# Issuing the gate product of the first expert stage one step ahead of the up product

**Trace summary.** How to read it: one execution, slowest core, us unless ns; L and a number is a source line. 1 busy time by engine, 2 the same in 40 slices (tenths; PEclk the granted TensorE clock), 3 DMA queues, 4 the chain that set the end, 5 groups by cost and what they waited for, 6 DMA issues and landing times.

```text
span 1536.6 us, 22268 instructions
## 1 busy us (share of the span) xinstructions
PE 1259.9 (82%) x8010; PEld 641.6 (42%) x8010; DVE 1133.0 (74%) x2049; ACT 1124.1 (73%) x1604; POOL 350.9 (23%) x434
## 2 busy tenths in 40 slices
PE   5699999876777677777777787788999988787996
PEld 3244444441111111111111145556767776565774
DVE  8888886467697797966669556668756576876898
ACT  4277777667999989999999733455565666877885
POOL 2500003440000000001000034445455465521000
PEclk9599999996888878887788897989999999999998
DMA  5300100013000000100000120013222234000111
GB/s 194 103 23 24 44 24 3 1 38 114 6 16 21 1 21 7 31 21 1 21 1 0 32 114 0 1 24 95 91 96 97 83 102 154 21 31 32 42 49 55
DMA packets 41086, 70.47 MB, mean 46 GB/s; under 512 B 6416, under 2 KB 14864, under 8 KB 40208
## 3 DMA queue, kind: packets, MB, share of 16 engines
q1 hardware_dynamic: 40976, 69.05, 14.3%
HBM read 59.26 MB, written 9.76 MB: 45 GB/s over the span
## 4 chain that ended last, share of the span: by engine, by line
PE 38%; DVE 22%; ACT 18%; issue 12%; POOL 6%; DMA 2%; SPq 1%; POOLq 0%; ACTq 0%; DVEq 0%
ACT SHARED L1134 11%; DVE SHARED L1170 6%; PE PS L823 5%; PE PS L1048 4%; PE PS L1035 3%; PE PS L787 3%; PE PS L645 2%; PE PS L2035 2%; PE PS L2037 2%; PE PS L2036 2%; POOL SHARED L2068 2%; PE PS L1349 2%; PE PS L2044 2%; PE PS L2041 2%; PE PS L712 2%
## 5 line engine op out<-in xcount | busy, mean ns | idle before, releaser
L1134 ACT ACTIVATE SHARED<-PS 128x1536 f32<-128x1536 f32 (+1 forms) x346 | 458.5, 1431 | 36.6 <-PE PS L1035 35.4
L1035 PE MATMUL PS<-QS,KS 48*128 48x512 bf16 (+1 forms) x1006 | 236.8, 460 | 125.5 <-ACT SHARED L1134 119.5
L1170 DVE TENSOR_TENSOR SHARED<-SHARED 128x1536 f32<-128x1536 f32 (+1 forms) x170 | 276.6, 1702 | 45.8 <-ACT SHARED L1134 45.8
L803 ACT ACTIVATE SHARED<-PS 128x512 f32<-128x512 f32 (+3 forms) x384 | 163.6, 493 | 72.5 <-PE PS L791 64.0
L1035 PEld LDWEIGHTS PS<-QS,KS 48*128 48x128 bf16 (+1 forms) x1006 | 40.5, 99 | 367.8 <-ACT SHARED L1134 337.8
L1048 PE MATMUL PS<-SHARED,Vg 128*16 128x512 f32 x1024 | 157.9, 694 | 5.3 <-DVE SHARED L1170 5.2
L2035 PE MATMUL PS<-ROUNDED 128*128 128x512 f32 x328 | 139.6, 426 | 20.5 <-DVE ROUNDED L2218 15.4
L732 DVE TENSOR_REDUCE NM<-PS 128x2 f32<-128x1024 f32 (+3 forms) x128 | 124.1, 1019 | 13.3 <-PE PS L718 12.6
L2036 PE MATMUL PS<-ROUNDED 128*128 128x512 f32 x328 | 131.6, 401 | 0.0
L2037 PE MATMUL PS<-ROUNDED 128*128 128x512 f32 x328 | 131.3, 400 | 0.0
L478 POOL COPY Vg<-XH 128x256 f32<-128x256 f32 x16 | 9.1, 575 | 482.7 <-PE PS L1048 292.6
(11 more groups left out here) (277 smaller groups left out, 2391.0 us busy)
## 6 DMA issues: line engine op xcount, KB each, us to landing
SHARED<-wx SPq DMA_DIRECT2D x64, 256.0 KB, 3.1
SHARED<-in_moe SPq DMA_DIRECT2D x3, 1600.0 KB, 10.5
SHARED<-wx SPq DMA_DIRECT2D x16, 224.0 KB, 2.9
SHARED<-kx SPq DMA_DIRECT2D x32, 96.0 KB
KS<-kx SPq DMA_DIRECT2D x32, 96.0 KB
SHARED<-wx SPq DMA_DIRECT2D x16, 192.0 KB, 2.9
SHARED<-wx SPq DMA_DIRECT2D x16, 160.0 KB, 2.7
qx<-SHARED SPq DMA_DIRECT2D x16, 128.0 KB, 2.4
```

The costliest lines, as they stand in the source:

```text
L803: act.activation(PB[t % 3][:, h, q0:CH], bank(RING0[n % 3], q0), ACT.Exp, scale=SCORE_SCALE)\
L1035: ins = pe.matmul(bank((v % 2) * GRP + f - a), KS[g % 2][r, h // 2, kt * P:kt * P + P], QS[g % 2][r, h // 2, qh * CH:(qh + 1) * CH], start ...
L1134: act.activation(dst, PS[:, (v % 2) * GRP * CH:((v % 2) * GRP + b - a) * CH], ACT.Exp if second == qh else ACT.Sigmoid, scale=SCORE_SCALE)\
L1170: dve.tensor_tensor(ex_tile(j), ex_tile(j), GR[w % RING][:, 0:(b - a) * CH], ALU.mult)\
```

**Timings so far.**

- measured time, median of 3: 1535.93 us
- profiled execution, its own time: 1538.53 us
- its span: 1536.6 us
- PE busy, whole span: 1259.9 us (82%)
- DVE, ACT, POOL busy, whole span: 1133.0, 1124.1, 350.9 us
- 1020 to 1300 us: PE busy: 255.44 of 280.00 us
- 1020 to 1300 us: DVE, ACT, POOL busy: 201.20, 163.63, 141.91 us
- 1150 to 1160 us: PE busy, granted clock: 10.00 of 10.00 us, 0.97
- 1070 to 1080 us: PE busy, granted clock: 7.74 of 10.00 us, 0.83
- 1030 to 1040 us: PE busy, granted clock: 8.21 of 10.00 us, 0.66
- 100 silus in the stage, first and last start of its rounding: 1029.3 and 1287.5 us

**Reference program.**

```python
combine_w = (one_hot(topk_idx, E) * topk_w[..., None]).sum(1)
g = einsum('th,eih->tei', x, gate_proj)
u = einsum('th,eih->tei', x, up_proj)
act = silu(g) * u
y = einsum('tei,ehi,te->th', act, down_proj, combine_w)
y = y + (silu(x @ shared_gate_w.T) * (x @ shared_up_w.T)) @ shared_down_w.T
```

**Patch.** PE issues the gate product of step `i + 1` ahead of the up product of step `i`, where it issued that of step `i`. Its wait for split weights is for the gate's alone there, and for the up's alone at the up product. On ACT, step `i` now holds the rounding of step `i - 1`, the silu of step `i + 1`, then the work beside; it held the silu of step `i`, the rounding of step `i - 1`, then the work beside. On DVE, where it does the product with the routing weights itself, that of step `i + 1` is issued at the end of step `i`, ahead of the work beside. The waits are the same, by step.

```diff
--- before.py
+++ after.py
@@ -2020,10 +2020,10 @@
             at = slice(k * RP * P, (k + 1) * RP * P)
             pool_split_weights(pool, 5, W5[m, k], raw[:, at], hi[:, at], rest[:, at])
 
-        def pe_split5(pe, c, r, names):
+        def pe_split5(pe, c, r, m):
             k = ORDER5[r] // RP
             if c == 0 and (r == 0 or ORDER5[r - 1] // RP != k):
-                pe.wait_ge(A[5, "w"], max(W5[m, k] for m in names) + 1)
+                pe.wait_ge(A[5, "w"], W5[m, k] + 1)
 
         def pool_rest_of_h(pool, n, c):
             pool.wait_ge(h_ready, edges[n].n_x(c))
@@ -2081,16 +2081,25 @@
                 k = slice(ORDER5[r] * D, ORDER5[r] * D + D)
                 pe_hidden_parts(pe, bank(5), (MDH[:, k], MDL[:, k]), (HD5[i % LAG5], HL5[i % LAG5]),
                                 r == 0, r == R2 - 1, A[5, "h"], i + 1).then_inc(A[5, "dm"], 1)
+
+            def gate(i):
+                c, r = divmod(i, R2)
+                k = slice(ORDER5[r] * P, ORDER5[r] * P + P)
+                if r == 0:
+                    pe.wait_ge(A[5, "htl"], c + 1)
+                pe_split5(pe, c, r, "g")
+                if i >= 2:
+                    pe.wait_ge(A[5, "sg"], i - 1)
+                pe_parts(pe, bank(i % 2), (MGH[:, k], MGL[:, k]), (chunk(hR, c), chunk(HTL[5], c)),
+                         True, True).then_inc(A[5, "gm"], 1)
+            gate(0)
             for i in range(N5):
                 c, r = divmod(i, R2)
                 x = (chunk(hR, c), chunk(HTL[5], c))
                 k = slice(ORDER5[r] * P, ORDER5[r] * P + P)
-                if r == 0:
-                    pe.wait_ge(A[5, "htl"], c + 1)
-                pe_split5(pe, c, r, "gu")
-                if i >= 2:
-                    pe.wait_ge(A[5, "sg"], i - 1)
-                pe_parts(pe, bank(i % 2), (MGH[:, k], MGL[:, k]), x, True, True).then_inc(A[5, "gm"], 1)
+                if i + 1 < N5:
+                    gate(i + 1)
+                pe_split5(pe, c, r, "u")
                 if i == 0:
                     pe.wait_ge(A[5, "sc"], 1)
                 elif i >= 3:
@@ -2158,16 +2167,21 @@
             def out(c):
                 act.wait_ge(A[5, "dm"], R2 * c + R2)
                 act.activation(chunk(OT5, c), bank(5), ACT.Copy).then_inc(A[5, "ot"], 1)
-            for i in range(N5):
-                c, r = divmod(i, R2)
+
+            def gate(i):
                 act.wait_ge(A[5, "gm"], i + 1)
                 if i >= 2 and (i - 2) % R2 < SHARED5:
                     act.wait_ge(A[5, "p"], i - 1)
                 elif i >= 2:
                     act.wait_ge(A[5, "t"], weighted(i - 1))
                 act.activation(SG5[i % 2], bank(i % 2), ACT.Silu).then_inc(A[5, "sg"], 1)
+            gate(0)
+            for i in range(N5):
+                c, r = divmod(i, R2)
                 if i:
                     upper(i - 1)
+                if i + 1 < N5:
+                    gate(i + 1)
                 if c and r == 2:
                     out(c - 1)
                 act_beside_moe5(act, c, r)
@@ -2219,8 +2233,6 @@
                    .then_inc(A[5, "h"], 1)
             for i in range(N5):
                 c, r = divmod(i, R2)
-                if r >= SHARED5 and not gate_on_pool5(c, r):
-                    gate5(dve, i)
                 if i:
                     rest(i - 1)
                 if r >= SHARED5:
@@ -2231,6 +2243,9 @@
                     gate = SG5[i % 2]
                 dve.wait_ge(A[5, "um"], i + 1)
                 dve.tensor_tensor(up_bank5(i), gate, up_bank5(i), ALU.mult).then_inc(A[5, "p"], 1)
+                c1, r1 = divmod(i + 1, R2)
+                if i + 1 < N5 and r1 >= SHARED5 and not gate_on_pool5(c1, r1):
+                    gate5(dve, i + 1)
                 dve_beside_moe5(dve, own, c, r)
             rest(N5 - 1)
 
```

**Forecast.** PE was taken as the limit most of the time, at 2.04 us a step with stops for DVE and silus. Six runs of stops times 1.37 us give 8.2, half taken: 1535.9 - 4.1, about 1532 us, between 1524 and 1538.

**Outcome.** The kernel needs nearly the same time, 0.48% less.

In a fresh comparison of 20 executions each, the changed kernel takes 1528.54 us (median; 1524.91 to 1539.37) and the kernel before 1537.73 us (1532.96 to 1544.47). These medians are 9.2 us apart. The ratio that the comparison gives is 0.9952 with a 95% interval of 0.9938 to 0.9965, so the change wins 0.48%, about 7.4 us (5.4 to 9.5, which holds the 9.2 too).

What follows compares the result with a forecast made beforehand.

Steps and rivals of the forecast that it cites:

- TensorE is the limit most of the time, with every step 2.04 us: Where the change acts: PE limits at 2.04 us a step, stopping for 15.4 us in 15 DVE waits, 5.1 in 4 silu waits.
- the gate's lead shortens VectorE's stops: DVE's product starts right behind the up product, up to 1.37 us nearer to PE; 4.1 us won over six runs of stops.
- the work beside on ScalarE "only slips behind one silu": On ACT the order of silus and roundings stays; only the work beside slips behind one silu; no gain counted.
- the lead is the change and the order a detail: What moves is the gate product, with silu and POOL's product, a step earlier; on ACT only the work beside slips.
- only the first of a run of stops gets shorter: DVE's loop of 1.99 us, hardly under PE's 2.04, stays behind once behind, so later stops close together do not shorten.
- The way to a slower kernel: ACT's work beside, between silu and rounding, delays PE at some ten places by about 0.6 us each: 1542 us, chance of slower 0.12.
- a stretch at the lower granted clock might vanish: Fewer stops may keep the clock up in a stretch like that of 0.83: another 1 us, outside the sum, stretching the range.

**Why the forecast held, and which of its terms was too small.**

The changed kernel took 1528.54 us, inside the forecast range of 1524 to 1538 us. The measured ratio of 0.9952 is 7.4 us; the forecast was 4.1 us. The main cause has two parts that work only together. TensorE's gate product, issued a step ahead, takes some 7 us off TensorE's waits for VectorE (15.4 to 8.1 us in the stage), and ScalarE's order, with the next silu ahead of its work beside, keeps that from coming back as waits for silus. What makes the order matter at the steps that decide is their activation-table loads, two of 1.28 us each: with ScalarE's old order put back at the seven steps that load tables the kernel took 1537.11 us, the time of before (1537.42 us on the same chip), and its stage was 7.97 us longer than in the changed kernel; with the table switches removed from both, the same edit moved the stage by 0.49 us, the other way. That it is the place of the reload, and not only the length of that work, is read from the timeline; work of equal length without loads was not run. The lengths of the stage are of one trace each.

- **That TensorE is the limit most of the time, with every step 2.04 us: not so.** Between the 100 roundings of the kernel before only 6 of 99 distances were 2.0 to 2.1 us; 32 were 1.9 to 2.0 us, the pace of VectorE's product, ScalarE's rounding and VectorE's rest, and 61 were longer.
- **That the gate's lead shortens VectorE's stops: right in mechanism; that the size came near is in part luck.** The step said that POOL's product, 1.31 us, holds VectorE's by up to 1.37 us behind the up product, and that six runs of stops at half of 1.37 us each make 4.1 us. Where no table loads disturb, the change made the stage 4.65 us shorter (249.40 to 244.75), and TensorE's waits for VectorE fell from 15.2 to 8.6 us. With the loads they fell alike, from 15.4 to 8.1 us. But the half was chosen and not worked out, and with the loads the lead wins its 4 us only where no silu stands behind them: with the old order at the seven steps the stage was 0.4 us shorter than before, with loads, and 5.1 us shorter without.
- **That the work beside on ScalarE "only slips behind one silu": the step that failed.** It was entered at no gain, and as the way to a slower kernel. Before, the order was rounding, work beside, load of silu's table, silu, next rounding. After, it is rounding, silu, work beside, next rounding, load. The load of 1.28 us leaves the way to the rounding, and at six of seven such steps the roundings stood 1.28 to 1.44 us closer; behind the last two of the seven the next step gave it back. Seven table loads of silu were in the trace of before and were not priced. The term that was set at zero costs 7.97 us of stage when it is taken away from the changed kernel at these steps. Reckoned the other way, 8.39 us won with loads less 4.65 won without, it is 3.7 us, but part of that is clock: of the two kernels without loads the changed one lost 6.9 us' worth of granted clock in the stage and the other 5.1.
- **That the lead is the change and the order a detail: not so.** The lead with ScalarE's old order took 1539.91 us against 1537.42, since TensorE's waits for silus rose from 5.1 to 20.2 us: a silu wanted a step earlier stood behind work beside, with two loads (10.2 us of the waits) or without any (7.1 us). ScalarE's order without the lead took 1540.03 us, because the silu moved ahead then waits for its gate product and makes the work behind it late.
- **That only the first of a run of stops gets shorter: half right.** The three stops while routing runs were 2.36, 2.26 and 1.75 us, and became 0.85, 1.99 and 0.86. The first fell by 1.51 us and the second by little, as argued, but the third lost 0.89 us too.
- **The way to a slower kernel, that the work beside would hold up the rounding: did not happen.** At these steps the work beside stood ahead of the rounding in the old order as well, with the silu; only the order among them changed.
- **That a stretch at the lower granted clock might vanish: no net gain.** Summing (1 - granted clock) times length over windows of 2 us, the stage loses 8.6 us' worth of clock in both kernels. One drop, at 1147 us before, is gone, and a later one, at 1258 us after, is longer.

The part behind the stage was 1.12 us longer in the changed kernel's trace; over the traces of all eight kernels it varies by 1.6 us, so this is not shown to be the change's.

The Trainium skill, "ScalarE: Activation LUTs", in "What ACT_TABLE_LOAD costs", gives about 1283 ns for a load, whatever the table; every load in these traces shows 1.28 us. The same sentence adds a drain of about 1380 ns to each switch, 2.66 us in all. No such time stands on ScalarE here: in the kernel before a rounding ended at 1141.72 us, the load ran from 1141.74 to 1143.02, and the exp behind it started at 1143.03, so the measured 1.28 us is the price. The same page, in "Table sets: the hidden batching unit", says that cheap functions such as copy and relu are in every set. The traces agree: the rounding, a copy, runs between the exps and the reload of silu's table with no load of its own, and that is what lets it go ahead of the reload.

**What to carry to other kernels.**

Where an engine of activations switches tables beside a pipelined loop, try to put the loop's table-free instruction (a copy, a rounding) between the foreign work and the next function that needs the loop's own table, so that the reload does not stand on the way to it. Giving one engine a lead moves every deadline of its feeders one step forward: look up what each feeder has queued ahead of that result, and move both in one change, as each half alone may gain nothing. When a reordering seems only to shift work on an engine, list the table loads around it and ask which side of them the critical instruction comes to stand on.

**What the runs showed of the hardware that was not expected.**

A stop can cost TensorE more than its own length, but need not. In the changed kernel with seven steps put back, this is TensorE's timeline behind a stop of 1.94 us:

```profile
1131.09 0.50 PE L2035 MATMUL PS<-ROUNDED 128*128 128x512 f32 x1 [1.94 <-ACT KS L2179]
1131.43 0.39 PE L2036 MATMUL PS<-ROUNDED 128*128 128x512 f32 x1
...
1132.74 0.63 PE L2041 MATMUL PS<-ROUNDED 128*128 128x512 f32 x1
1133.17 0.63 PE L2042 MATMUL PS<-ROUNDED 128*128 128x512 f32 x1
1133.60 0.63 PE L2044 MATMUL PS<-ROUNDED 128*128 128x512 f32 x1
```

Its busy time, clock and the rest in windows (length, then busy us of PE, PE's weight loads, DVE, ACT and POOL with their instructions, granted clock, DMA share, GB/s), first of that kernel, then of the changed one at the same steps, where the stop was 1.04 us:

```profile
1132.00:1136.00 4.00, 4.00 (x12) 3.13 (x11) 3.54 (x6) 1.35 (x4) 2.96 (x3) 0.57 0.18 64
```

```profile
1131.00:1135.00 4.00, 3.86 (x17) 3.08 (x18) 2.85 (x6) 2.15 (x5) 3.17 (x3) 1.00 0.28 98
```

Matmuls that came every 0.23 us come every 0.43: the granted clock averages 0.57 in these 4 us, that is, it is at the lower level, 1.2 GHz, for most of them, where the changed kernel's stays at 2.4 GHz and finishes 17 matmuls for 12. By the sum over windows of 2 us the stage with seven steps put back loses 12.0 us' worth of clock, against 8.6 in the changed kernel. So part of what the order saves at these steps is clock, not waiting.

The length of the stop does not decide it alone. In the same kernel a stop of 1.95 us left the clock up:

```profile
1191.44 0.50 PE L2035 MATMUL PS<-ROUNDED 128*128 128x512 f32 x1 [1.95 <-ACT KS L2179]
```

```profile
1191.00:1195.00 4.00, 3.56 (x15) 2.93 (x16) 2.90 (x5) 2.46 (x5) 2.86 (x3) 1.00 0.02 9
```

So did the stop of 2.36 us at 1066.61 in the kernel before (1.00 from 1066 to 1070 us), while a stop of 1.34 us at 1145.93 there was followed by 0.50 from 1148 to 1150 us.
